# Layer 1 as one loop: attention blocks between the feed-forward matmuls of preceding tiles

### What does this kernel compute?

```python
x = x + _layernorm(_L0_attn_ref(_layernorm(x), W))
x = x + _layernorm(_L0_ffn_ref(_layernorm(x), w1, w2, ...))   # HIDDEN 4096, ternary weights,
x = x + _layernorm(_L1_attn_ref(_layernorm(x), wq, ...))      #   rows of activations quantised
x = x + _layernorm(_L1_ffn_ref(_layernorm(x), w1, w2))        #   to -128..127

# layer 1's attention: 8 heads, 2 key/value heads, latent width 32, causal
q = (x @ wq); k = k_lat @ wk_up; v = v_lat @ wv_up
scores = einsum('bqhrd,bkhd->bhrqk', q, k) * HEAD_DIM ** -0.5
y = softmax(where(causal, scores, min)) @ v
return y @ wo

# layer 1's feed-forward
wq = clip(round(w / mean|w|), -1, 1) * mean|w|
xq = clip(round(x * 127 / max_row|x|), -128, 127) / (127 / max_row|x|)
return bitlinear(gelu(bitlinear(x, w1)), w2)
```

### Which lines change?

`feed_forward` replaces the two calls of `ffn` and `l1_attention`. Both layers are now built from a plan: every piece of work is put at a time, the pieces are sorted by it, and each engine issues its own pieces in that order. The times fix the order alone; waits are by semaphores as before.

Layer 0's loop gets, between its own work, the reading, averaging, rounding and storing to DRAM (fp8) of layer 1's feed-forward weights in 64 pieces, the casts and foldings of its attention weights, and the layer norm of each finished tile, stored as bf16 rows. Two normalising passes of each tile move from VectorE to ScalarE, and the row maximum of the hidden row is taken in four parts.

Layer 1's loop goes in periods: the first matmul of tile t in a burst, then attention blocks of later tiles with the parts of the second matmul of tile t-1 between them. Queries of a tile are projected in that loop, the residual row goes through DRAM between attention and feed-forward, and each exponential or hidden block takes one of two shared PSUM buffers. The ring for maxima, projections and output has two buffers (three before), and ScalarE does most of the rounding passes of the feed-forward.

```diff
     def build(self):
         self.constants()
         self.l0_attention()
-        self.ffn(0)
-        self.l1_attention()
-        self.ffn(1)
+        self.feed_forward()
...
+    def layer0(self, w1q, w2q, wqa, woa, sw):
...
+        for k, at in enumerate(spread(NP, 0.2 * PERIOD, 15.6 * PERIOD)):
+            put(at - 9, "ldp", k)
+            put(at, "abs", k)
...
+        for k, at in enumerate(spread(NP, 16.3 * PERIOD, 31.3 * PERIOD)):
+            put(at - 9, "ldp", NP + k)
+            put(at, "rnd", k)
+            put(at + 2.5, "sgn", k)
+            put(at + 5, "stp", k)
...
+    def layer1(self, w1q, w2q, wqa, woa, sw):
...
+        P, BURST, NX = 48.0, 17.0, 3
...
+        early = {0: -44, 1: -37, 2: -30, 3: -21.5, 4: -12.5}
+        n_early, windows = 15, NT - 2
+        blocks = NT * (NT + 1) // 2
+
+        def when(n):
+
+            if n < n_early:
+                i = max(k for k in range(5) if k * (k + 1) // 2 <= n)
+                return early[i] + 1.5 * (n - i * (i + 1) // 2)
+            at = (n - n_early) * windows / (blocks - n_early)
+            return int(at) * P + BURST + (at - int(at)) * (P - BURST)
...
+            units = max_units(i)
+            pairs = len(units) // 2
+            for k, at in enumerate(spread(pairs, begin, done - 0.3)):
+                for n in range(2):
+                    put(at + 0.01 * n, "max", *units[2 * k + n])
+                    put(at + 0.4 + 0.01 * n, "mx", *units[2 * k + n])
...
+            for j in range(i + 1):
+                at = when(i * (i + 1) // 2 + j)
+                put(at, "st", i, j)
+                put(at + 0.4, "exp", i, j)
+                put(at + 3.0, "av", i, j)
...
+            for k, at in enumerate(spread(16, S, S + BURST)):
+                put(at, "f1", t, k // 4, k % 4)
+                if k % 4 == 3:
+                    put(at + 0.6, "gelu", t, k // 4)
+                    put(at + 2.0, "hm", t, k // 4)
+            put(S + BURST + 2.8, "hs", t)
+            for k in range(4):
+                put(S + BURST + 3.6 + 3.4 * k, "hr", t, k)
...
+            if t < NT - 2:
+                lo, hi = S + P + BURST, S + 2 * P
...
+            for k, at in enumerate(spread(8, lo, mid - 0.9) + spread(8, mid + 0.9, hi)):
+                put(at, "f2", t, k // 8, k % 8)
...
+            S2 = [self.psS[:, 0:1024], self.psS[:, 1024:2048]]
+            psF, acc = self.psO[:, 0:512], self.psO[:, 512:1024]
+            ring = [self.psP[:, 0:512], self.psP[:, 512:1024]]
```

More of the change, by code:

```diff
@@ L30, in at, with spread, numbered @@
         return self.sem, self.base + value
+def spread(n, lo, hi):
+    return [lo + (hi - lo) * (k + 0.5) / n for k in range(n)]
+def numbered(plan):
+    items = [item for _, item in sorted(plan, key=lambda p: p[0])]
+    count, num = {}, {}
+    for item in items:
+        count[item[0]] = count.get(item[0], 0) + 1
+        num[item] = count[item[0]]
+    return items, num
 class Prog:
@@ L597, in l0_attend, with ternary @@
                       (stats, NT), (yn, NT)])
-    def ternary(self, L, m, src, dest, mean, recip, ring, part, wabs, cut):
+    def ternary(self, m, src, dest, mean, recip, ring, part, wabs, cut):
         psM = self.psS
@@ new lines, in feed_forward @@
+    def feed_forward(self):
+        d = self.d
+        w1 = d["w1T_0"].rearrange("(c p) h -> c p h", p=128)
+        w2 = d["w2T_0"].rearrange("(b c p) h -> b p c h", c=4, p=128)
+        with contextlib.ExitStack() as ph:
+            w1q = self.sb("w1q", [128, 8, HID], F8, ph)
+            w2q = self.sb("w2q", [128, 32, D], F8, ph)
+            wqa = self.sb("wqa", [128, 8, 384], BF16, ph)
+            woa = self.sb("woa", [128, 2, D], BF16, ph)
+            sw = self.sb("sw", [128, 8], F32, ph)
+            with contextlib.ExitStack() as wph:
+                ring = [self.sb("wring%d" % k, [128, HID], F32, wph) for k in range(3)]
+                wabs = self.sb("wabs", [128, HID], BF16, wph)
+                part = self.sb("wpart", [128, 9], F32, wph)
+                self.ternary(0, lambda n: w1[n].rearrange("p (o h) -> p o h", o=1),
+                             lambda n: w1q[:, n, :], sw[:, 1:2], sw[:, 0:1], ring, part, wabs, 1)
+                self.ternary(1, lambda n: w2[n],
@@ L705, in ffn, with piece, put, of @@
                              lambda n: w2q[:, n * 4:n * 4 + 4, :].rearrange("p c h -> p (c h)"),
                              sw[:, 3:4], sw[:, 2:3], ring, part, wabs, 4)
+            self.layer0(w1q, w2q, wqa, woa, sw)
+            self.layer1(w1q, w2q, wqa, woa, sw)
+    def layer0(self, w1q, w2q, wqa, woa, sw):
+        d, half = self.d, self.neghalf
+        PERIOD, NX, NP = 30.6, 4, 64
+        w1 = d["w1T_1"].rearrange("(c p) h -> c p h", p=128)
+        w2 = d["w2T_1"].rearrange("(b c p) h -> b p c h", c=4, p=128)
+        def piece(n):
+            if n < 32:
+                return w1[n // 4][:, n % 4 * 1024:n % 4 * 1024 + 1024]
+            return w2[(n - 32) // 4][:, n % 4, :]
+        plan = []
+        def put(time, *item):
+            plan.append((time, item))
+        for t in range(NT):
+            S = t * PERIOD
+            if t < NX:
+                put(-60 + t, "ldx", t)
+            else:
+                put(S - 1.72 * PERIOD, "ldx", t)
+            A = S - 1.55 * PERIOD
+            put(A, "sx", t)
+            put(A + 4.5, "nx", t)
+            put(A + 14, "qx", t)
+            put(A + 18.5, "turnx", t)
+            for k, at in enumerate(spread(16, S, S + 0.5 * PERIOD)):
+                put(at, "f1", t, k // 4, k % 4)
+                if k % 4 == 3:
+                    put(at + 0.6, "bh", t, k // 4)
+                    put(at + 2.0, "gelu", t, k // 4)
+                    put(at + 3.4, "hm", t, k // 4)
+            H = S + 0.5 * PERIOD + 4.6
+            put(H, "hs", t)
+            put(H + 1.4, "hq", t, 0)
+            put(H + 4.2, "turnh", t, 0)
+            put(H + 4.1, "hq", t, 1)
+            put(H + 7.0, "turnh", t, 1)
+            for k, at in enumerate(spread(16, S + 1.5 * PERIOD, S + 2 * PERIOD)):
+                put(at, "f2", t, k // 8, k % 8)
+                if k % 8 == 7:
+                    put(at + 0.7, "oz", t, k // 8)
+            Z = S + 2 * PERIOD + 1.9
+            put(Z, "sz", t)
+            put(Z + 4.0, "nz", t)
+            put(Z + 8.5, "stx", t)
+            put(Z + 8.6, "s1", t)
+            put(Z + 12.5, "n1", t)
+            put(Z + 14.2, "stn", t)
+        for k, at in enumerate(spread(NP, 0.2 * PERIOD, 15.6 * PERIOD)):
+            put(at - 9, "ldp", k)
+            put(at, "abs", k)
+        for m in range(2):
+            put((8.3 + 7.7 * m) * PERIOD, "mean", m)
+        for k, at in enumerate(spread(NP, 16.3 * PERIOD, 31.3 * PERIOD)):
[3 more added lines that the diff above has]
+            put(at + 5, "stp", k)
+        put((NT + 0.6) * PERIOD, "ld8")
+        put(-50, "lds")
+        put(0.4 * PERIOD, "small")
+        for k in range(16):
+            at = (0.8 + k * 0.42) * PERIOD
+            put(at - 9, "ldw", k)
+            put(at, "cast", k)
+            put(at + 2, "fold", k)
+            put(at + 4, "folded", k)
+        items, num = numbered(plan)
+        def of(kind):
+            return [item for item in items if item[0] == kind]
+        with contextlib.ExitStack() as ph:
+            def sb(name, shape, dt):
+                return self.sb("l0_" + name, shape, dt, ph)
+            b1r = sb("b1r", [128, HID], F32)
+            gar = sb("gar", [128, D], F32)
+            ber = sb("ber", [128, D], F32)
+            b2r = sb("b2r", [128, D], F32)
@@ L708, in ffn @@
             h = sb("h", [128, HID], F32)
-            hq = [sb("hq%d" % k, [128, HID], BF16) for k in range(2)]
+            hq = sb("hq", [128, HID], BF16)
             hqT = [sb("hqT%d" % k, [128, 32, 128], BF16) for k in range(2)]
@@ L729, in ffn @@
[L729 to L736, removed]
@@ L779, in tensor @@
-            def tensor(te):
[L780 to L798, removed]
-                        for e2 in range(2):
[L800 to L806, removed]
-                    if t < NT:
-                        for c in range(4):
-                            f1(t, c)
-                    if t >= 1:
-                        f2(t - 1)
@@ new lines, in layer0 @@
+            wst = [sb("wst%d" % k, [128, D], F32) for k in range(3)]
+            w8 = [sb("w8%d" % k, [128, D], F8) for k in range(2)]
+            wcs = sb("wcs", [128, D], BF16)
+            wsm = sb("wsm", [128, 2, 8, 64], F32)
+            wsu = sb("wsu", [128, 2, 32], F32)
+            wub = sb("wub", [128, 2, 32], BF16)
+            bnx = sb("bnx", [128, 12], F32)
+            bnz = sb("bnz", [128, 12], F32)
+            st = [sb("st%d" % k, [128, 24], F32) for k in range(4)]
+            zst = [sb("zst%d" % k, [128, 16], F32) for k in range(2)]
@@ new lines, in layer0, with sig @@
+            part = sb("part", [128, 68], F32)
+            junk = sb("junk", [128, D], BF16)
```

(214 more changed lines are left out.)

1575 lines of the change are left out of this document (804 added, 771 removed).

### Where does the old version spend its time?

One profiled execution on the slowest core, in us unless ns is written; L12 is line 12 of the kernel. 1 busy time (PEld: TensorE's weight loads), 2 busy tenths in 40 slices (PEclk: granted clock), 3 DMA queues, 4 the chain that ended last, 5 costly groups with the idle time before them and its releaser, 6 DMA issues.

```text
span 4767.3 us, 50832 instructions; the slowest of 8 cores (4751.5 to 4767.3 us)
## 1 busy us (share of the span) xinstructions
PE 3764.2 (79%) x16088; PEld 1455.8 (31%) x16088; DVE 2749.6 (58%) x3696; ACT 1338.7 (28%) x1302; POOL 767.8 (16%) x1128
## 2 busy tenths in 40 slices
PE   5899998103989988983688899999982059999998
PEld 2344443001434433431222222222210024444443
DVE  3433443234777777775656666666632356666664
ACT  3212222242111111111244445545563421111111
POOL 0101122102333332322211100000000001111111
PEclk9999999556999999996655555555555579999999
DMA  7633445793332333237411000000006934333332
GB/s 210 122 61 74 86 97 121 249 306 122 76 80 69 76 75 80 66 73 197 117 57 38 30 28 29 20 20 21 18 28 200 305 116 95 80 84 91 84 84 67
DMA packets 590082, 459.10 MB, mean 96 GB/s; under 512 B 522752, under 2 KB 522752, under 8 KB 585600
## 3 DMA queue, kind: packets, MB, share of 16 engines
q1 hardware_dynamic: 589824, 455.84, 35.9%
HBM read 260.08 MB, written 67.11 MB: 69 GB/s over the span
## 4 chain that ended last, share of the span: by engine, by line
PE 52%; DVE 15%; DMA 15%; SPq 5%; ACT 4%; issue 4%; POOL 3%; DVEq 2%; POOLq 0%; ACTq 0%
PE psS L789 10%; PE psP L800 5%; PE psP L1436 5%; PE psS L1419 5%; PE psO L800 5%; PE psS L391 5%; PE psO L1392 4%; DMA wring<-w1T 3%; DMA wring<-w2T 3%; DVE st L866 3%; SPq L757 3%; DMA xt<-xres 2%; PE psP L1392 2%; DVE h L876 2%; DVE h L858 2%
## 5 line engine op out<-in xcount | busy, mean ns | idle before, releaser
L789 PE MATMUL psS<-w1q,xqT 128*128 128x512 fp8e4 x4096 | 932.7, 388 | 245.8 <-DMA xqT<-xq 136.9
L1541 ACT ACTIVATE a_pT<-psS 128x1024 bf16<-128x1024 f32 x528 | 540.3, 1024 | 401.9 <-PE psS L1419 334.4
L789 PEld LDWEIGHTS psS<-w1q,xqT 128*128 128x128 bf16 x4096 | 405.1, 100 | 762.8 <-issue 309.3
L1482 DVE TENSOR_REDUCE a_mx<-psO 128x1 f32<-128x512 f32 (+2 forms) x715 | 472.8, 680 | 217.8 <-PE psO L1392 103.3
L800 PE MATMUL psP<-w2q,hqT 128*128 128x512 fp8e4 x2048 | 451.8, 382 | 10.7 <-DMA hqT<-hq 10.7
L800 PE MATMUL psO<-w2q,hqT 128*128 128x512 fp8e4 x2048 | 447.2, 379 | 0.0
L1392 PE MATMUL psO<-a_kT,a_qT 32*128 32x512 bf16 (+3 forms) x770 | 342.2, 564 | 43.9 <-ACT a_z L1556 42.3
L939 ACT ACTIVATE h<-h 128x1024 f32<-128x1024 f32 x128 | 135.2, 1057 | 848.8 <-DVE h L858 848.5
L866 DVE TENSOR_REDUCE st<-h 128x1 f32<-128x4096 f32 x64 | 282.9, 4420 | 150.1 <-ACT h L947 110.1
L947 ACT ACTIVATE h<-psS,st 128x1024 f32<-128x1024 f32 x128 | 142.5, 1114 | 717.4 <-PE psS L789 707.3
L1436 PE MATMUL psP<-a_pT,a_vl 128*33 128x512 bf16 x1056 | 318.4, 610 | 14.5 <-ACT a_pT L1541 14.5
(11 more groups left out here) (214 smaller groups left out, 4361.7 us busy)
## 6 DMA issues: line engine op xcount, KB each, us to landing
wring<-w1T SPq DMA_DIRECT2D x32, 2048.0 KB, 13.9
wring<-w2T SPq DMA_DIRECT2D x32, 2048.0 KB, 14.3
xt<-xres SPq DMA_DIRECT2D x64, 512.0 KB, 3.7
a_xt<-xres SPq DMA_DIRECT2D x64, 512.0 KB, 4.3
b_xt<-x SPq DMA_DIRECT2D x32, 512.0 KB, 5.7
b_xr<-x SPq DMA_DIRECT2D x32, 512.0 KB, 5.2
xres<-b_yz SPq DMA_DIRECT2D x32, 512.0 KB, 3.1
xres<-z SPq DMA_DIRECT2D x32, 512.0 KB, 2.6
```

What stands on the lines that cost most here:

```text
L789: mm = te.matmul(ps1[c % 2][:, e2 * 512:e2 * 512 + 512], xqT[t % 2][:, k, :], w1q[:, k, col:col + 512], start=(k == 0), stop=(k == 7))
L1482: v.tensor_reduce(out=mx[i % 2][:, heads[0]:heads[0] + nh, c:c + 1], in_=ring[place[s] % 3][:, 0:nh * w].rearrange("p (n w) -> p n w", n=n ...
L1541: s_.activation(out=pT[n % 3][:], in_=stb[n % 2], func=AF.Exp, bias=0.0, scale=1.0).then_inc(expd, 1)
```

### How fast was the old version?

| what | value |
|---|---|
| time, median of 3 runs | 4813.79 us (4776.06 to 4859.15) |
| profiled execution, its own time | 4768.85 us |
| its span, slowest core | 4767.3 us |
| span of the cores | 4751.5 to 4767.3 us |
| TensorE busy | 3764.2 us (79%) |
| VectorE busy | 2749.6 us (58%) |
| ScalarE busy | 1338.7 us (28%) |
| GpSimd busy | 767.8 us (16%) |

### What was expected?

TensorE bounds both layers: layer 0 to near 2125 us plus 20, then layer 1's 1,525 us, 5 us waits a tile and 100 us lead-in and tail, 1,785; ending near 3,930, with lost clock 3,980 us, range 3,780 to 4,400.

### What happened to the run time?

New time over old: 0.8986, so faster.

The changed kernel took 4,336 us (median of 4 runs, 4,290.92 to 4,369.14) where the kernel before took 4,800 in the same comparison: a ratio of 0.8986, 95% interval 0.8871 to 0.9101. In a second comparison the ratio was 0.8974 (0.8938 to 0.9011). Some executions are slower because the cores of one die are granted a lower clock in them; the medians are over all executions, the ratios, intervals and profiles over the undisturbed ones. The forecast of 3,980 us had the direction and a range that holds the time; the time came out 9% above it.

The account below looks back on a forecast made before the run.

Parts of the forecast that it names:

- 545 us of preparation and ternary weights: Layer 1: 315 us preparation and 230 us ternary weights leave the path, 545 us at once.
- the clock as what decides: Layer 1's mixed loop: attention ran at 0.50, feed-forward at 0.99; at full clock 1,525 us of TensorE time.
- the small matmuls would pull it down wherever they are mixed in: Layer 1, strongest way to the other side: attention's matmuls pull the clock to 0.5, about 4,850 us; no chance of its own.
- VectorE and ScalarE do not bound layer 1: Layer 1's loop: VectorE needs some 38 us a tile, ScalarE some 36, against TensorE's 48.
- TensorE's waits: Layer 1's loop: 5 us a tile allowed for waits such as those from the maxima's ring with two buffers.
- Layer 0's end: End of layer 0's feed-forward loop: little changes from near 2125 us, 20 us added for a longer tail.
- VectorE gives two passes away and gets one: Layer 0's loop: VectorE, 77% busy, swaps two passes for one; the loop stays bound by TensorE, 90% busy.
- The clock of the mixed loop: Layer 1's loop: some stretches lose the clock, 50 us allowed, bringing 3,930 to 3,980 us.
- TensorE's work at full clock: Layer 1: attention 525 us, feed-forward 920, projections 80, together 1,525 us or 48 us a tile.
- simply halved: Layer 1's attention: TensorE time of about 1,050 us at clock 0.50 becomes 525 at full clock.
- The lead-in and the tail: Start and end of layer 1: 100 us allowed for both together.

### Why was the prediction right in direction and range, and 300 us too low?

**The main cause: attention's matmuls got the clock back because feed-forward matmuls stand between them.** Alone, in the old kernel, attention keeps TensorE 92% busy and runs at a granted clock of 0.50 of full speed, the lower of the two levels; in the changed loop TensorE is as busy, 91%, and runs at 0.94. With layer 1's attention and feed-forward in sequence, and all the rest of the change kept, the kernel took 4,668 us instead of 4,289 (profiled executions), and TensorE was busy 3,909 us instead of 3,523 with the same 15,864 matmuls recorded. Of the 478 us gained on the kernel before (4,767), about 380 are thus the mixing. The other 100 are what the hidden stages left when their costs were paid. The forecast took 545 us of preparation and ternary weights off the path; by the old trace they were about 415, 170 of preparation up to attention's first matmul at 2,335 and 244 of standing TensorE behind attention. With the two parts in sequence these were gone, but layer 0's loop ended 52 us later (2,217 for 2,165) and attention, with the queries' projections in it, took 1,512 us instead of 1,277.

**The mixing must be fine.** The prediction named the clock as what decides, and feared that the small matmuls would pull it down wherever they are mixed in. They did so for long only where they stood alone: with the feed-forward in one burst of 128 matmuls each period, the clock was 0.50 in the attention stretch and 1.00 in the burst, and the kernel took 4,804 us, as long as before the change. With four feed-forward matmuls between every few small ones the clock mostly holds (0.94). Grains between four and 128 were not tried.

**Steps of the sum that held.** VectorE and ScalarE do not bound layer 1: they are busy 61% and 58% of its loop, 37 and 35 us a tile where 38 and 36 were forecast. TensorE's waits were put at 5 us a tile and measured 154.5 us over 31 tiles, 5.0.

**Steps that were mis-sized.** Together they are 309 us, from 3,980 to 4,289. All four went the same way; the range held the time because it was wide.

- Layer 0's end: forecast at 2,145 us, measured 2,231, 86 more. The old loop's end was read 40 us too early (it ended at 2,165), the new loop starts 6 us later, and it grew by 60 us where 20 had been allowed. The forecast said that VectorE gives two passes away and gets one, so that the loop stays TensorE's. What it missed is who runs beside whom. The trace of the changed kernel, one tile's quantising (start us, duration, engine):

```profile
1710.02 2.36 POOL L1241 TENSOR_TENSOR l_y<-l_y,l_gar 128x1024 f32<-128x1024 f32 x1 [1.54 <-ACT l_y L1120]
...
1710.51 2.95 DVE L1069 TENSOR_SCALAR l_h<-l_h,l_st,magic 128x2048 f32<-128x2048 f32 x1
...
1712.52 3.14 POOL L1244 TENSOR_TENSOR l_y<-l_y,l_ber 128x1024 f32<-128x1024 f32 x1
...
1713.61 3.14 DVE L1074 TENSOR_SCALAR l_hq<-l_h,magic 128x2048 bf16<-128x2048 f32 x1
...
1717.33 1.33 DVE L1069 TENSOR_SCALAR l_h<-l_h,l_st,magic 128x2048 f32<-128x2048 f32 x1
1718.81 1.29 DVE L1074 TENSOR_SCALAR l_hq<-l_h,magic 128x2048 bf16<-128x2048 f32 x1
```

  VectorE's pass takes 1.3 us when GpSimd is idle and about 3 beside GpSimd's multiplication by gamma or addition of beta: it ends some 1.1 us after GpSimd's pass does, as if it had waited for it. GpSimd's second pass, begun while VectorE's was under way, took 3.14 us where the first took 2.36. The Trainium skill says in "SBUF — State Buffer", section "Who interferes with whom", that a VectorE instruction in a two-port mode and a GpSimd instruction exclude each other for the whole instruction; this trace agrees, with 2.95 us against 1.33, though no row names the mode of a pass. The old loop had a smaller meeting of the kind: between 1,500 and 2,000 us VectorE's pass over z, beside GpSimd's multiplication, took 1,940 ns on average, and the pass of the same shape over y 812:

```profile
L906 DVE TENSOR_SCALAR z<-z,zst 128x1024 f32<-128x1024 f32 x16 | 31.0, 1940 | 0.0
...
L825 DVE TENSOR_SCALAR y<-xt,st 128x1024 f32<-128x1024 f32 x15 | 12.2, 812 | 50.1 <-POOL st L973 50.1
```

  That was 1.1 us a tile. In the changed kernel four passes a tile lose 3.4 us (2,095 and 2,214 ns on average, against 1,342 and 1,286 with gamma and beta left out). With gamma and beta left out the loop took 982 us instead of 1,092 and the profiled kernel 4,176; with the 64 pieces of work on layer 1's weights left out instead, the loop still took 1,077. So the new work on ScalarE and the DMA queues was nearly free, and the new place of GpSimd's old work was not. The 110 us without gamma and beta are more than the 60 by which the loop grew: leaving them out also frees the old loop's share and shortens the way to quantising, so they are not the price of the meeting alone.

- The clock of the mixed loop: 50 us were allowed for stretches that lose it (from a row of the old preparation that shows 0.73, not 0.6 to 0.7). At 0.94, about 105 us was lost, 55 more. Part of it lies at the loop's start: up to 2,460 us no second matmul stands between attention's yet, and the mean clock of those 98 us is 0.75. Later the half-clock stretches mostly begin a few us behind a wait of 1 us or more, 21 of 28 (TensorE, changed kernel):

```profile
3000.14 0.39 PE L1576 MATMUL psS<-l_qm,l_kT 34*128 34x512 bf16 x2
3002.56 0.89 PE L1559 MATMUL psP<-l_kT,l_qz 32*128 32x512 bf16 x2 [2.02 <-ACT l_za L1814]
...
3007.04 1.89 PE L1645 MATMUL psO<-w2q,l_hqT 128*128 128x512 fp8e4 x4
3008.86 0.61 PE L1593 MATMUL psO<-l_pT,l_vl 128*33 128x512 bf16 x2
3009.40 0.61 PE L1576 MATMUL psS<-l_qm,l_kT 34*128 34x512 bf16 x2
...
3015.93 1.04 PE L1645 MATMUL psO<-w2q,l_hqT 128*128 128x512 fp8e4 x4
...
3017.86 1.04 PE L1645 MATMUL psO<-w2q,l_hqT 128*128 128x512 fp8e4 x4
3018.83 0.39 PE L1593 MATMUL psO<-l_pT,l_vl 128*33 128x512 bf16 x2
3019.16 0.39 PE L1576 MATMUL psS<-l_qm,l_kT 34*128 34x512 bf16 x2
```

  A wait of 2.02 us for ScalarE's copy out of the shared ring is followed, from 3,004.4 to about 3,014.8, by some 10 us in which four feed-forward matmuls take 1.89 us instead of 1.04: if the wait is what set it off, it cost about three and a half times its length. With that copy moved to VectorE, waits fell by 14 us, the time at the half clock by 34, and the loop by 31.

- TensorE's work at full clock: 48 us a tile in the forecast, about 52 measured (1,712 us between the waits, less 105 for the clock, over 31 tiles), some 130 us in all. Two things raise it. Attention's time was read only from 2,440 us on: from its first matmul at 2,335 TensorE was busy 1,137 us and not 1,050, which is 43 more when halved. And it was simply halved. But a pair of its small matmuls, which starts every 0.54 us at half clock, starts every 0.33 at full, not every 0.27; and four feed-forward matmuls between them take 0.97 us, where four in a long run take 0.87 (64 in 13.98, in the old trace):

```profile
2128.08 13.98 PE L800 MATMUL psO<-w2q,hqT 128*128 128x512 fp8e4 x64
```

- The lead-in and the tail: from layer 0's last matmul to the first feed-forward matmul of layer 1 131 us passed, and 60 from the first matmul of the last tile to the end. The forecast had 100 for both, and 53 for that tile; measured were 39 more. In the lead-in attention's first blocks run with no feed-forward matmul among them, and the clock is 0.62 to 0.64.

The four are 86, 55, 130 and 39 us.

### What carries over to other kernels?

Before pricing a merge of two stages, read the granted clock of each: a stage whose TensorE is busy but at half clock is worth more as filling between full-array matmuls than its busy time says, and it must be interleaved finely: every few matmuls worked here, one burst of 128 a period did not. In such a loop a wait of TensorE can cost more than its length: here 14 us less of waiting came with a loop shorter by 31. When work moves between engines, look at which GpSimd passes now run beside VectorE's passes, and compare the mean duration of a pass before and after; here leaving GpSimd's two passes out shortened layer 0's loop by 110 us, and leaving out the 64 pieces of weight work that had been added shortened it by 8 to 15.

### What did the runs show of the hardware that was not expected?

- TensorE at 0.50 with 92% busy time is not at the lower level because it waits more: in the mixed loop it is 91% busy at 0.94. Where matmuls with 32 or 34 contraction rows, or 33 output columns, ran with no feed-forward matmuls between them, the windows read in three different programs show the lower level (the old kernel 0.50, the sequence 0.52, the attention stretch between bursts 0.50).
- Waits of about 2 us in the mixed loop were often followed by half clock: the clock was 0.57 on average in the 12 us behind the one shown, and 1.00 in the 10 us after that. Not every such wait was: one of 2.0 us at 3,068.7 us cost little beyond itself. What decides between them was not tried.
- Doubling the clock shortened the pairs of small matmuls by 0.54/0.33 = 1.6, not 2. An estimate from the rows shown: each change from one kind of matmul to another adds about 0.1 us at either clock. At full clock four feed-forward matmuls among small ones take 0.97 us and in a long run 0.87; at half clock they take 1.82 (from 3,007.04 to 3,008.86) and twice 0.87 is 1.74; and a pair takes 0.33 where one feed-forward matmul of as many columns takes 0.22 in a run. What the change consists of was not tried.
